# Two attentions of a decoder: four places for moved groups, the output product one tile later, and a few products whose result nobody reads

### What does this kernel compute?

```python
# a1: attention over the tokens themselves, with rotary positions
xn = (x - mu) / jnp.sqrt(var + 1e-05) * gamma + beta
q = xn @ Wq                        # 128 -> 1024
k, v = jnp.split(xn @ Wkv, 2, axis=-1)
q, k, v = map(to_heads, (q, k, v))
q = apply_rope(pos, q) * SCALE     # t * cos + rotate_half(t) * sin
k = apply_rope(pos, k)
sim = where(causal_mask, neg, einsum('bhid,bhjd->bhij', q, k))
out = einsum('bhij,bhjd->bhid', softmax(sim), v).reshape(b, n, INNER) @ Wo

# x3: attention to the context, without positions
attention = einsum('HIi,BTI,Bti->BHTt', einsum('HIO,HiO->HIi', w_q, w_k), x_query, x_key)
attention = softmax(where(mask, attention / sqrt(kq_dim), -1e30))
output = einsum('HIi,BtI->BHti', einsum('HIO,HOi->HIi', w_v, w_o), x_value)
output = einsum('BHTt,BHtI->BTI', attention, output)
```

### What was edited?

- In a1 the copied groups and the moved groups get four places each instead of two (two of the moved ones in another buffer), ScalarE copies unit by unit instead of two units at once, and the copy of a group waits for the addition of the group four before it. Units are made in three PSUM banks instead of four.
- The output product goes to bank 3, which this frees, and it stands one tile later in TensorE's order, between the transposition and the context of the next tile. VectorE's addition to the residual, the statistics and GpSimd's reciprocal root follow it. The transposition waits for the copy of the context before, no longer for the addition.
- The first values stand behind two units after the first scores. In x3 twelve units stand ahead of the loop over tiles instead of sixteen, and the loop makes units in five tiles instead of four. In tiles without units ScalarE copies the context behind the values.
- TensorE makes three products of 512 columns whose result is read by nobody, after x0 and again after x1.
- Two pairs of semaphores are merged to make room for the new ones.

```diff
@@ places and semaphores
-        direct64, swapped64 = (arena[:, 2048 * i:2048 * i + 2048].rearrange("p (b n) -> p b n", b=2) for i in range(2))
+        direct64 = [arena[:, 1024 * b:1024 * b + 1024] for b in range(4)]
+        swapped64 = [arena[:, 4096 + 1024 * b:5120 + 1024 * b] for b in range(2)] + [
+            hatm[:].rearrange("p a b c -> p (a b c)")[:, 1024 * b:1024 * b + 1024] for b in range(2)]
...
@@ SyncE: the moves
             for g in range(16):
-                sp.wait_ge(s["b_direct"], g + 1)
+                sp.wait_ge(s["b_direct"], 2 * g + 2)
                 for j in range(4):
-                    sp.dma_start(swapped64[32 * (j ^ 1):32 * (j ^ 1) + 32, g % 2], direct64[32 * j:32 * j + 32, g % 2]).then_inc(sb_moved[g % 2], 16)
+                    sp.dma_start(swapped64[g % 4][32 * (j ^ 1):32 * (j ^ 1) + 32], direct64[g % 4][32 * j:32 * j + 32]).then_inc(sb_moved[g % 4], 16)
@@ TensorE
+            def unread_products(n):
+
+                for _ in range(n):
+                    pe.matmul(bank(3), ident, HT[:, 0:512], start=True, stop=True)
...
                 def unit(n):
...
-                    if rope and n >= 4:
-                        pe.wait_ge(s["b_direct"], n // 2 - 1)
-                    elif n >= 4:
-                        pe.wait_ge(s["x3_staged"], n - 3)
+                    if n >= 3:
+                        pe.wait_ge(s["b_direct" if rope else "x3_staged"], n - 2)
...
-                        mm = pe.matmul(PS[:, n % 4, 256 * c:256 * c + 256], weight[:, f * P:(f + 1) * P], tokens, start=True, stop=True)
+                        mm = pe.matmul(PS[:, n % 3, 256 * c:256 * c + 256], weight[:, f * P:(f + 1) * P], tokens, start=True, stop=True)
...
                 def turn(t):
...
                     if t:
-                        pe.wait_ge(s["b_yadd"], n)
+                        pe.wait_ge(s["b_context_staged"], n)
...
                 def output(t):
 
                     pe.wait_ge(s["b_context_staged"], base + t + 1)
+                    if t:
+                        pe.wait_ge(s["b_yadd"], base + t)
                     for c in range(8):
-                        mm = pe.matmul(PS[:, 6, 0:P], context64[:, c], W[name + "_wo"][:, c * P:(c + 1) * P],
+                        mm = pe.matmul(PS[:, 3, 0:P], context64[:, c], W[name + "_wo"][:, c * P:(c + 1) * P],
                                        start=(c == 0), stop=(c == 7))
...
-                for n in range(12 if rope else 8):
+                ahead = 16 if rope else 12
+                for n in range(ahead - 4):
                     unit(n)
...
                 scores(0)
-                for n in range(12 if rope else 8, 16 if rope else 12):
+                for n in range(ahead - 4, ahead - 2):
                     unit(n)
                 values(0)
-                for n in range(12, 16) if not rope else ():
+                for n in range(ahead - 2, ahead):
                     unit(n)
                 for t in range(NT):
-                    more = range(16 + 4 * t, 20 + 4 * t) if t < 4 else ()
+                    more = range(32)[ahead + 4 * t:ahead + 4 * t + 4]
                     if t + 1 < NT:
                         scores(t + 1)
                     for n in more[0:1]:
                         unit(n)
                     turn(t)
                     for n in more[1:2]:
                         unit(n)
+                    if t:
+                        output(t - 1)
                     context(t)
                     for n in more[2:3]:
                         unit(n)
                     if t + 1 < NT:
                         values(t + 1)
                     for n in more[3:4]:
                         unit(n)
-                    output(t)
+                output(NT - 1)
...
             deformable()
+            unread_products(3)
             layernorm_turn("f0")
...
             pe.wait_ge(s["rest_loaded"], 16)
+            unread_products(3)
             layernorm_turn("f1")
@@ ScalarE
-                def direct(g):
-
-                    if g >= 2:
-                        act.wait_ge(s["b_staged"], g - 1)
-                    act.wait_ge(s["b_unit_ready"], 2 * g + 2)
-                    act.activation(direct64[:, g % 2], PS[:, 2 * (g % 2):2 * (g % 2) + 2].rearrange("p b n -> p (b n)"), ACT.Copy).then_inc(s["b_direct"], 1)
+                def direct(n):
+
+                    g = n // 2
+                    if g >= 4 and n % 2 == 0:
+                        act.wait_ge(s["b_staged"], g - 3)
+                    act.wait_ge(s["b_unit_ready"], n + 1)
+                    act.activation(direct64[g % 4][:, 512 * (n % 2):512 * (n % 2) + 512], PS[:, n % 3], ACT.Copy).then_inc(s["b_direct"], 1)
...
+                rope = name == "a1"
+                take, ahead = (direct, 16) if rope else (unit, 12)
+                for n in range(ahead - 4 if rope else ahead - 2):
+                    take(n)
                 exps(0)
                 values(0)
+                for n in range(ahead - 4 if rope else ahead - 2, ahead):
+                    take(n)
                 for t in range(NT):
+                    more = range(32)[ahead + 4 * t:ahead + 4 * t + 4]
                     for n in more[0:1]:
+                        take(n)
                     turned(t)
                     for n in more[1:2]:
+                        take(n)
                     if t + 1 < NT:
                         exps(t + 1)
-                    context(t)
+                    if more:
+                        context(t)
                     for n in more[2:3]:
+                        take(n)
                     if t + 1 < NT:
                         values(t + 1)
+                    if not more:
+                        context(t)
                     for n in more[3:4]:
+                        take(n)
@@ GpSimd, in the loop over tiles
-                    rstd(FOLLOWING[name], t, t % 2)
+                    if t:
+                        rstd(FOLLOWING[name], t - 1, (t - 1) % 2)
+                rstd(FOLLOWING[name], NT - 1, 1)
@@ VectorE
                 def add(t):
                     dve.wait_ge(s["b_y"], base + t + 1)
-                    tt(X[:, t], X[:, t], PS[:, 6, 0:P], ALU.add).then_inc(s["b_yadd"], 1)
+                    tt(X[:, t], X[:, t], PS[:, 3, 0:P], ALU.add).then_inc(s["b_yadd"], 1)
...
                     if t:
-                        tile_norm(FOLLOWING[name], t - 1, (t - 1) % 2)
+                        add(t - 1)
+                    if t >= 2:
+                        tile_norm(FOLLOWING[name], t - 2, t % 2)
                     if t + 1 < NT:
                         denominators(t + 1)
-                    add(t)
+                add(NT - 1)
+                tile_norm(FOLLOWING[name], NT - 2, 0)
                 tile_norm(FOLLOWING[name], NT - 1, 1)
```

More of the change, by code:

```diff
@@ L264, in decoder_program @@
             turned_copied qk_ready v_ready v_staged v_cleared av_ready o_ready ot_staged wo_own_ready y_ready y_added q_wide q_wide_staged off_ready
-            x0_residual x0_lines x0_split lines_ready d_source d_kv d_kv_staged d_distance d_abs d_hat d_keys d_values d_spread_copied d_products d_scores
-            d_shifted d_exps d_weights d_spread d_weighed d_summed b_unit_ready b_direct b_qk_read b_staged b_v_ready b_v_staged b_wv b_wv_staged b_context b_context_staged b_scores
+            x0_residual prepared x0_split lines_ready d_source d_kv d_kv_staged d_distance d_abs d_hat d_keys d_values d_spread_copied d_products d_scores
+            d_shifted d_exps d_weights d_spread d_weighed d_summed b_unit_ready b_direct b_qk_read b_staged b_v_ready b_v_staged weights_staged b_context b_context_staged b_scores
             b_shift b_exp b_sum x3_staged b_probs b_turned b_copied b_y b_yadd lam_in lam_exp diff_var diff_rstd m_gate_up m_silu m_hidden m_down
-            m_scaled m_added c_mask c_rank c_slots c_scattered c_loaded c_turned c_copied c_up c_gelu c_down c_ycopied c_stored0 c_stored1 g_in g_prepared g_setup g_setup_copied
+            m_scaled m_added c_mask c_rank c_slots c_scattered c_loaded c_turned c_copied c_up c_gelu c_down c_ycopied c_stored0 c_stored1 g_in g_setup g_setup_copied
             g_sig g_states g_out e_mask e_rank e_slots e_scattered e_turned e_copied e_out e_ocopied e_wloaded x_final stored routing_logits routing_shift
@@ L273, in decoder_program @@
         ring_loaded = [sem(f"ring_loaded{i}") for i in range(RING2)]
-        sb_moved = [sem(f"sb_moved{i}") for i in range(2)]
+        sb_moved = [sem(f"sb_moved{i}") for i in range(4)]
         e_stored = [sem(f"e_stored{i}") for i in range(BUF3)]
@@ L747, in deformable @@
                 pe.matmul(PS[0:NQ, 4, 2 * P:2 * P + 1], point_row, ident[:, 0:1], start=True, stop=True)
-                pe.matmul(PS[:, 4, 0:P], W["ones"], kv_bias[:, 0], start=True, stop=True).then_inc(s["x0_lines"], 1)
+                pe.matmul(PS[:, 4, 0:P], W["ones"], kv_bias[:, 0], start=True, stop=True).then_inc(s["prepared"], 1)
                 queries(0)
```

(45 more changed lines are left out.)

### What did one profiled run look like?

The page is one execution under the profiler, slowest core; times in us unless marked ns, Lnnn a source line. Parts: engine busy times, 40 slices in busy tenths (PEclk is TensorE's granted clock), DMA queues, the critical chain, the costliest instruction groups (busy, mean ns, idle before and its releaser), DMA issues.

```text
span 1008.4 us, 19824 instructions
## 1 busy us (share of the span) xinstructions
PE 695.4 (69%) x7795; PEld 490.5 (49%) x7795; DVE 560.9 (56%) x1200; ACT 342.3 (34%) x634; POOL 293.8 (29%) x342
## 2 busy tenths in 40 slices
PE   2777399979955898867897666666385479984050
PEld 2655044446633576645565454455375268753040
DVE  6674866754444688478445575576201435654421
ACT  1111356623212444455332563454021145541010
POOL 3222011113443478301145355001302202230605
PEclk9885599988977899978699685677568679996575
DMA  9200000000104333000032000000042600005162
GB/s 346 99 1 1 8 7 7 3 2 24 32 24 101 79 82 76 3 2 1 8 113 87 1 1 1 1 1 1 23 133 95 219 1 2 3 2 209 40 171 59
DMA packets 33707, 52.07 MB, mean 52 GB/s; under 512 B 9840, under 2 KB 23280, under 8 KB 33120
## 3 DMA queue, kind: packets, MB, share of 16 engines
q1 hardware_dynamic: 26944, 44.52, 14.1%
q0 software_dynamic: 1808, 4.07, 1.4%
q10 hardware_dynamic: 4880, 2.43, 0.8%
HBM read 34.58 MB, written 7.60 MB: 42 GB/s over the span
## 4 chain that ended last, share of the span: by engine, by line
issue 45%; PE 18%; POOL 14%; DVE 10%; POOLq 6%; DMA 3%; ACT 3%; DVEq 1%; SPq 1%; ACTq 0%
PE PS L788 4%; POOL ln_rstd L1449 3%; POOLq L1572 3%; POOL X L1571 3%; POOLq L1448 2%; DVE arena L1644 2%; PE PS L850 2%; DVE probs L1644 2%; PE PS L947 2%; PE PS L795 2%; POOL hatm L1581 2%; PE PS L955 2%; PE PS L816 1%; POOL slots L1576 1%; POOL probs L1550 1%
## 5 line engine op out<-in xcount | busy, mean ns | idle before, releaser
L1447 POOL TENSOR_TENSOR ln_var<-ln_mv,eps_col 128x1 f32<-128x1 f32 (+1 forms) x66 | 19.5, 295 | 241.5 <-DVE ln_mv L1651 220.2
L896 PE MATMUL PS<-HT,wx 128*128 128x512 f32 x160 | 82.7, 644 | 1.5 <-ACT HT L1085 1.5
L1571 POOL TENSOR_TENSOR X<-X,arena 128x512 f32<-128x512 f32 x40 | 50.6, 1268 | 83.4 <-DVE arena L1644 83.2
L387 PE MATMUL PS<-pack_const,H 128*128 128x128 f32 x96 | 22.7, 396 | 64.0 <-DVE H L1656 51.1
L788 PE MATMUL PS<-HT,arena 128*128 128x256 f32 x192 | 57.6, 446 | 8.6 <-ACT arena L1294 6.9
L1644 DVE TENSOR_TENSOR arena<-arena,PS 128x512 f32<-128x512 f32 x40 | 27.4, 686 | 62.8 <-ACT arena L1342 62.8
L1550 POOL TENSOR_TENSOR probs<-probs,rden 128x512 f32<-128x512 f32 x32 | 36.6, 1165 | 74.4 <-DVE rden L2067 74.4
L1644 DVE TENSOR_TENSOR arena<-arena,pack_const 128x1024 f32<-128x1024 f32 x32 | 46.4, 1490 | 20.3 <-DMA arena<-arena 20.3
L904 PEld LDWEIGHTS PS<-wx,arena 128*128 128x128 f32 x320 | 43.1, 198 | 24.6 <-issue 16.4
L1342 ACT ACTIVATE arena<-PS 128x512 f32<-128x512 f32 x40 | 23.9, 597 | 81.2 <-PE PS L896 81.2
L387 PEld LDWEIGHTS PS<-pack_const,H 128*128 128x128 f32 x96 | 17.6, 205 | 68.0 <-DVE H L1656 55.1
(11 more groups left out here) (403 smaller groups left out, 1751.1 us busy)
## 6 DMA issues: line engine op xcount, KB each, us to landing
arena<-arena SPq DMA_DIRECT2D x64, 128.0 KB, 2.3
arena<-in_w SPq DMA_DIRECT2D x16, 512.0 KB, 5.6
arena<-in_w SPq DMA_DIRECT2D x8, 1024.0 KB, 11.2
wx<-in_moe SPq DMA_DIRECT2D x20, 192.0 KB, 2.4
arena<-in_attn SPq DMA_DIRECT2D x1, 3072.0 KB, 16.3
slots<-hat SPq DMA_DIRECT2D x1, 2048.0 KB, 8.7
arena<-in_attn SPq DMA_DIRECT2D x1, 2048.0 KB, 7.8
probs<-slots SPq DMA_DIRECT2D x8, 256.0 KB, 3.8
```

The source lines that it names most:

```text
L387: mm = pe.transpose(PS[:, t // 4, (t % 4) * P:(t % 4 + 1) * P], H[:, t, :], ident)
L896: mm = pe.matmul(bank(2 * h + i), wx[:, p, i], HT[:, 512 * h:512 * h + 512], start=True, stop=True)
L1571: pool.tensor_tensor(x, x, moe_t[:, h], ALU.add).then_inc(s["m_added"], 1)
```

### How long did it take before?

| | |
|---|---|
| time, median of three runs | 1002.84 us |
| the profiled execution: its own time, its span | 1010.37 us, 1008.4 us |
| TensorE busy | 695.4 us (69%) |
| VectorE, ScalarE, GpSimd busy | 560.9, 342.3, 293.8 us |
| a1: first unit, first scores, scores of tile 7, last norm's reciprocal root | 299.89, 329.17, 412.24, 428.46 us |
| x3: first unit, first scores, scores of tile 7, last reciprocal root | 813.53, 823.71, 894.68, 914.59 us |
| the rotation products of a1 on VectorE (line 1644, arena, 128x1024) | 32 of 1490 ns on average, 46.4 us |
| TensorE idle before the transpositions of the layer norms (line 387) | 64.0 us, 51.1 of it ended by VectorE's H |

### What was predicted before the run?

It took VectorE as the first attention's limit and TensorE as nearly full in the second. Gains of 5 + 5 + 3 + 1, near 14 us, less some lost to VectorE and GpSimd disturbing each other, gave 990.5 us, range 983 to 999.

### Did it help?

New time over old: 1.0059, so slower.

The changed kernel takes 1007.29 us (median of seven runs, 1004.96 to 1010.68) against 1002.0 us before (seven runs, too): ratio 1.0059, 95% interval 1.0032 to 1.0086. It is slower by about 6 us where 12 us less were forecast.

A forecast was written before the change was run, and what follows sets the result against it.

The forecast's parts named there:

- the forecast's four gains: First attention: 5 us at the first scores, 5 over seven tiles; second attention: 3; unread products: 1; near 14 us less.
- The 3 us in the second attention: Second attention: 2 us less in the one interval that gets short, 1 us less ahead of the loop.
- its addition leaves the loop between scores: First attention: output one tile later takes its addition out, 11.2 us per tile instead of 11.9, 5 us less over seven.
- in the second attention reordering buys nothing, and the output in front of the next scores goes: Second attention: TensorE already busy 39.89 of 42 us; behind that, 2.05 us of output leaves a 9.14 us tile.
- The 1 us forecast ahead of the loop: Second attention, before the loop over tiles: 1 us less, part of the 3 us forecast there.
- first scores 5 us sooner: First attention: with four places copies run as fast as products come; first scores at about 324 instead of 329.17 us.
- VectorE becomes the limit at 11.2 us per tile: First attention, tile 0 to 7: 32 rotation products of 1.49 us plus five to six us per tile, some 90 us.
- The rival that collisions of division and rotation are the loss: First attention, from the follow-ups: GpSimd's division and VectorE's rotation slow each other, division 3.87 us instead of 2.04; no chance given.
- the products, 1 us: Six unread products, mostly in idle TensorE time: 1 us gained for the clock they may hold, cost nothing.
- The forecast's other side: Each of 16 tiles stretched by 0.5 us, start gains nothing: ends at 1008 us; chance of slower 0.03.

### Why was the prediction wrong?

**Main cause: the output product one tile later, which was counted as a gain, costs more than all the rest brings.** With that part alone put back, together with the copy, the addition and the norm that go with it, the kernel took 998.82 us, 0.9935 of the time before (0.9899 to 0.9970), where the change as made has 1.0059 (1.0032 to 1.0086). In the traces the first attention takes 136.7 us with the later output and 128.5 without, the second 103.2 and 101.7. Of the 8.2 us in the first attention 4.1 lie between the scores of tile 6 and tile 7, where TensorE's same products took 2.8 us longer at a lower granted clock (0.72 against 1.00), 2.2 between those of tile 4 and tile 5, and 2.0 behind the last scores; the other intervals nearly cancel.

Of the forecast's four gains, the first scores of the first attention came 1.2 us sooner instead of 5. From tile 0's to tile 7's scores it took 87.5 us, where 83.1 were measured before and 78 forecast. The 3 us in the second attention did not come (103.2 us against 103.1). The 1 us for the products is not settled.

**Step "its addition leaves the loop between scores": it came to stand in front of the sums.** The prediction took the addition to the residual out of the loop and counted 5 us. It did not read VectorE's new order: the addition of tile t-1 and the norm of tile t-2 now stood before the sums of tile t+1, which the division and then the transposition need. In a tile with rotations they held the sums up by 2.57 us, 1.82 of them for the norm's scaling, which now ran beside a GpSimd addition and took 0.33 us before. TensorE then waited for the division 1.32 us between the scores of tiles 4 and 5, and 2.65 us between those of 5 and 6. With the sums put ahead of the addition and the norm, and nothing else, the kernel took 1004.76 us (0.9992, 0.9960 to 1.0024), and the first attention 131.3 us, 5.4 less; 3.2 of it are these two intervals.

What is open in this step: the norm stood in front of the sums before the change too, so the addition alone was not tried, and with the sums first the division also collided less with the rotation (3.0 us instead of 3.9), so the two are not separated. The order also closes a ring (sums, division, transposition, output, addition, sums), in which VectorE was seen idle for 3.82 us. That the ring costs is not shown: that wait stood behind an output product at the lower clock, it was 1.28 us in the run without the products, and the ring's 8.75 us are hardly more than the 8.70 us that a late tile took at full clock with the sums first and half the rotation left out.

**Step "in the second attention reordering buys nothing, and the output in front of the next scores goes": it was not in the way there.** The output at the end of a tile gave ScalarE two microseconds to copy values and units before the next scores. Without it TensorE, busy 41.87 of 42.16 us before, was busy 41.91 of 44.09: half a microsecond of waiting for copies in each of four tiles, more than the 0.85 us won in a late tile. With the output put back TensorE was busy for all of 41.86 us. That the totals before and after agree says little: either trace ran some products at a lower clock (before, the last values 3.51 us instead of 1.98 and the last output 3.40 instead of 2.05; after, the values of tile 1 3.61 instead of 1.98). The 1 us forecast ahead of the loop did not come either: from the first unit to the second tile's scores it took 21.3 us, where it was 20.6. In the late tiles of the first attention the same cover is missing: TensorE waits there 1.21 us for the copy of the values, where before it waited 0.74 us for the turned probabilities.

**Behind the last scores the later output costs again.** From tile 7's scores of the first attention to the last reciprocal root the kernel before took 16.3 us, the changed one 18.05, since the output of tile 6 now stands between transposition and context of tile 7 and the transposition waits for a copy of the context that ScalarE makes later (2.19 us of waiting); put back, 16.05.

**Step "first scores 5 us sooner": they came 1.2 us sooner.** The copies did run ahead. But then all rotations stood ready at once beside GpSimd's additions, and a rotation product beside an addition took up to 3.3 us instead of 1.2, an addition up to 3.26 instead of 2.35. With half of the rotation left out the first scores came 4.4 us earlier, so VectorE is what sets them. The Trainium skill, page "SBUF — State Buffer", section "Who interferes with whom", states that a VectorE instruction with two inputs in SBUF contends with a GpSimd instruction that reads SBUF. This trace agrees in kind: VectorE's products with both operands in SBUF were stretched, while products with one operand in PSUM stayed at 1.23 us beside GpSimd.

The prediction also took a line for another: 304.30 us, where it lets the second group's copy end, is the end of the first; the second ended at 306.02. This changes nothing in its sum.

**Step "VectorE becomes the limit at 11.2 us per tile": only in part, and near the number by luck.** With the sums put first, the last two tiles with units took 11.35 us each, VectorE busy for 10.9 to 11.0 of it and TensorE for 11.0. With half of the rotation left out VectorE was busy for 7.1, and the tile still took 11.35: TensorE is the floor. VectorE was the limit from tile 1 to tile 2 (15.4 us, 11.4 with half the rotation).

**The rival that collisions of division and rotation are the loss is not cleared.** Keeping them apart by a wait brought the division back from 3.87 to 2.04 us and left the first attention at 136.9 us, but VectorE then waited 10.5 us for the division. So avoiding the collision this way gains nothing; what it costs by itself stays open.

**Step "the products, 1 us": not settled.** Without them the median was 1011.56 us against 1007.29, but the intervals of the ratios overlap. That they cost nothing did not hold: in front of the second expert layer they delayed the transpositions by 1.4 us (486.56 against H ready at 485.2). They let its first products run in 1.96 us instead of 3.75.

The four places were a gain as forecast: with copies held two groups back the first attention took 140.6 us instead of 136.7. The forecast's other side, half a microsecond per tile from the later output, the banks and the copies, was named and given 3 in 100; in the second attention the later output did this, and it should have been worked out. (16 tiles of 0.5 us make 1010.8 us out of 1002.84; the 1008 written there need a gain elsewhere that is not named.)

### What carries over to other kernels?

When a step is moved one tile later, write down the new order of every engine that takes part, and follow each wait through it: work that left one engine's loop may come to stand in another's queue in front of something urgent, here the addition and the norm in front of the sums. Work at the end of a tile that seems to stand in front of the next one may be what covers another engine's copies; before it is moved, ask which copies will then be waited for. More places only let work come earlier: if it then meets its neighbour on another engine, look at what the two cost side by side. And before a long wait in a trace is taken for the cause, look at the clock in front of it and at the same wait in another execution.

### What was not expected of the hardware?

- A lower granted clock can make a short wait dear. TensorE had stood still for 1.33, 1.32 and 2.43 us in the 12 us before the scores of tile 6; from 401.2 to 406.7 us it was granted 0.50, the lower of its two levels (1.2 of 2.4 GHz), the output product took 3.62 us instead of 1.95, and the interval ran at 0.72. With copies held two groups back, waits of 1.33 and 2.44 us were followed by an interval at full clock, so these waits alone do not explain the fall.
- The norm's scaling on VectorE (one 128x128 operand and two columns) took 1.82 us instead of 0.33 beside a GpSimd addition.
- The runs with the products whose result nobody reads lie closer together: 1004.96 to 1010.68 us in seven runs of the changed kernel, 1002.95 to 1005.34 in ten with the sums first, 994.09 to 1000.13 in ten with the output put back, but 1006.04 to 1016.62 in ten runs without the products and 997.03 to 1010.15 in 25 of the kernel before. Four runs with copies held two groups back, which have the products, spread from 1011.83 to 1019.17, so that the products are the reason is not shown.
